# Attention: splitting maxima and scaling heads on GpSimd, laying out results by transfers

## The edit

The split of the maxima moves from VectorE to GpSimd, as three dependent operations in place of two. The results are not turned any more: the transfer queue copies the 16 rows of each head from `OT` to their place in `xo`, and the row of sums to DRAM. For each pair of groups the sums are read back as 128x32, inverted by VectorE in one operation, written to DRAM, and read back broadcast over the 16 rows of each head; GpSimd multiplies `xo` with them. Turning the heads (in the lead-in of the next batch and at the start of the MLP) is left out, so a batch has 8 pieces instead of 12. The output projection now waits for the last scaling of its batch. VectorE's inversion stands in its program at the last step of the group after a pair; for the last pair that is behind the batch's last group and ahead of the next batch's rotation.

```diff
-        PIECES = (("turn", 0), ("turn", 1), ("out", 0), ("out", 1), ("turn", 2), ("out", 2), ("out", 3), ("turn", 3),
-                  ("out", 4), ("out", 5), ("out", 6), ("out", 7))
+        PIECES = tuple(("out", n) for n in range(2 * NT))
...
+                for g in range(NG):
+                    k, w = divmod(g, 2)
+                    pairs = b * NG // 2 + k
+                    sp.wait_ge(ot_done, g + 1)
+                    if g == 0 and b:
+                        sp.wait_ge(o_proj, 2 * NT)
+                    for j in range(G):
+                        row = w * HW + j * HD
+                        sp.dma_start(xo[row:row + HD, k, :], OT[32 * j:32 * j + HD, :]).then_inc(ot_sent, 16)
+                    sp.dma_start(totals[pairs, w * G:(w + 1) * G, :], OT[HD::32, :]).then_inc(ot_sent, 16)
+                    if w:
+                        sp.wait_ge(ot_sent, OT_SENT * (b * NG + g + 1))
+                        sp.dma_start(sums[:], totals[pairs].rearrange("h (i x) -> (h i) x", x=32)).then_inc(sums_in, 16)
+                        sp.wait_ge(inverted, pairs + 1)
+                        sp.dma_start(inverses[pairs].rearrange("h (i x) -> (h i) x", x=32), sums[:]).then_inc(sums_out, 16)
+                        sp.wait_ge(sums_out, 16 * (pairs + 1))
+                        if pairs >= 1:
+                            sp.wait_ge(scaled, pairs)
+                        for h in range(2 * G):
+                            sp.dma_start(factors[h * HD:(h + 1) * HD, :], inverses[pairs, h].partition_broadcast(HD)).then_inc(factors_in, 16)
...
-                    if kind == "turn":
-                        if n == 0:
-                            pe.wait_ge(prev["o_done"], NG)
-                        for c in range(DT):
-                            mm = nc.tensor.transpose(out[:, c * P:(c + 1) * P], heads[:, n, c * P:(c + 1) * P], ident[:])
-                        mm.then_inc(h_turned, 1)
...
+                    if n == 0:
+                        pe.wait_ge(scaled, b * NG // 2)
...
-                    if kt == 1 and g >= 1:
-                        turn_results(g - 1)
...
+                    if b * NG + g >= 1:
+                        act.wait_ge(ot_sent, OT_SENT * (b * NG + g))
                     nc.scalar.activation(OT[:], psO[:], ACT.Copy).then_inc(ot_done, 1)
...
+                def invert_sums(k):
+                    dve.wait_ge(sums_in, 16 * (b * NG // 2 + k + 1))
+                    nc.vector.reciprocal(sums[:], sums[:]).then_inc(inverted, 1)
...
-                    if mk == NT - 1 and m < NG:
-                        keep_maxima(m)
-                    if kt == 1 and g >= 1:
-                        normalise(g - 1)
+                    if kt == NT - 1 and g >= 2 and g % 2 == 0:
+                        invert_sums(g // 2 - 1)
...
+            def split_maxima(pool, m):
+
+                pool.wait_ge(maxed, (m + 1) * G * NT)
...
+                hi, lo = (nm[:, m % 3].rearrange("p t (j x) -> p t j x", j=G)[:, :, :, x] for x in range(2))
+                nc.gpsimd.tensor_scalar(hi, mx[:, m % 3], -1.0, None, ALU.mult).then_inc(nm_high, 1)
+                pool.wait_ge(nm_high, b * NG + m + 1)
+                nc.gpsimd.tensor_tensor(rest[:], mx[:, m % 3], hi, ALU.add).then_inc(nm_rest, 1)
+                pool.wait_ge(nm_rest, b * NG + m + 1)
+                nc.gpsimd.tensor_scalar(lo, rest[:], -1.0, None, ALU.mult).then_inc(nm_done, 1)
+
+            def scale_heads(pool, k):
+
+                pool.wait_ge(ot_sent, OT_SENT * (b * NG + 2 * (k + 1)))
+                pool.wait_ge(factors_in, 16 * 2 * G * (b * NG // 2 + k + 1))
+                nc.gpsimd.tensor_tensor(xo[:, k, :], xo[:, k, :], factors[:], ALU.mult).then_inc(scaled, 1)
...
+                for m in range(NG):
+                    split_maxima(pool, m)
+                    if m >= 4 and m % 2 == 0:
+                        scale_heads(pool, m // 2 - 2)
+                for k in range(NG // 2 - 2, NG // 2):
+                    scale_heads(pool, k)
...
-                for t in range(NT):
-                    turn_heads(t)
                 project_out(0)
```

More of the change, by code:

```diff
@@ L953, in stage_experts, with stage_attention @@
         sp_.clear()
-def stage_attention(nc, X, ident, ident16, gate, results, ahead, late, ins):
+def stage_attention(nc, X, ident, ident16, gate, results, softmax_rows, ahead, late, ins):
     H, HD = 32, 16
@@ L992, in stage_attention @@
         Pr = sb("Pr", [P, NP_, 2, S])
-        Vgu, words, sign, shift, heads, xo, Wout, bout = (late.Vgu, late.words, late.sign, late.shift, late.heads, late.xo, late.Wout, late.bout)
+        Vgu, words, sign, shift, xo, Wout, bout = (late.Vgu, late.words, late.sign, late.shift, late.xo, late.Wout, late.bout)
         xn = Pr[:, 0:2].rearrange("p i w s -> p (i w) s")
@@ L1010, in stage_attention @@
         OT = sb("OT", [P, S])
-        rec = sb("rec", [P, NT, G])
+        factors = sb("factors", [P, S])
+        totals, inverses = softmax_rows
+        OT_SENT = 16 * (G + 1)
+        sums = sb("sums", [P, 32])
+        rest = sb("rest", [P, NT, G])
         ring = a_.ps("ring", [P, 3, S])
@@ L1068, in ring_order @@
                     order.append(("maxima", m - 1))
-                if kt == 1 and g >= 1:
-                    order.append(("results", g - 1))
             return order
@@ L1088, in batch @@
                 p_.sem(n) for n in ("proj", "v_proj", "v_done", "rot_done", "hi_done", "lo_done", "parts", "evac"))
-            scored, maxed, nm_done, nm_turned, nmT_done, st_done, exp_done, av_done, ot_done, o_turned, o_done = (
-                p_.sem(n) for n in ("scored", "maxed", "nm_done", "nm_turned", "nmT_done", "st_done", "exp_done", "av_done", "ot_done", "o_turned", "o_done"))
+            scored, maxed, nm_done, nm_turned, nmT_done, st_done, exp_done, av_done, ot_done = (
+                p_.sem(n) for n in ("scored", "maxed", "nm_done", "nm_turned", "nmT_done", "st_done", "exp_done", "av_done", "ot_done"))
             first = run == "first"
-            h_turned, xo_done, o_proj, biased, added = (None if first else p_.sem(n) for n in ("h_turned", "xo_done", "o_proj", "biased", "added"))
+            o_proj, biased, added = (None if first else p_.sem(n) for n in ("o_proj", "biased", "added"))
             readded, rstd_done = (p_.sem(n) if first else None for n in ("readded", "rstd_done"))
@@ L1116, in batch @@
             a_.sems.extend(p_.sems)
-            marks.append(dict(lo_done=lo_done, maxed=maxed, nmT_done=nmT_done, o_done=o_done, xo_done=xo_done, added=added, av_done=av_done,
-                              rot_done=rot_done, nm_done=nm_done, nm_turned=nm_turned, o_turned=o_turned, xn_done=xn_done, proj=proj,
+            marks.append(dict(lo_done=lo_done, maxed=maxed, nmT_done=nmT_done, added=added, av_done=av_done,
+                              rot_done=rot_done, nm_done=nm_done, nm_turned=nm_turned, xn_done=xn_done, proj=proj,
                               v_proj=v_proj, rstd_done=rstd_done, consts=consts))
@@ L1131, in claim @@
                         pe.wait_ge(marks[of]["nmT_done"], n + 1)
[L1132 to L1135, removed]
                     elif kind == "out":
@@ L1211, in project_out @@
                     out = claim(pe, (kind, n))
-                    if kind == "turn":
-                        if n == 0:
-                            pe.wait_ge(prev["o_done"], NG)
-                        for c in range(DT):
-                            mm = nc.tensor.transpose(out[:, c * P:(c + 1) * P], heads[:, n, c * P:(c + 1) * P], ident[:])
-                        mm.then_inc(h_turned, 1)
[L1218 to L1226, removed]
+                    t, w = divmod(n, 2)
+                    if b == 1 and n == 0:
+                        pe.wait_ge(wout_in, 32)
+                    if n == 0:
+                        pe.wait_ge(scaled, b * NG // 2)
+                    for c in range(DT):
+                        mm = nc.tensor.matmul(out[:, 0:WIDE], xo[:, c, t * P:(t + 1) * P], Wout[:, c, w * WIDE:(w + 1) * WIDE],
+                                              start=(c == 0), stop=(c == DT - 1))
+                    mm.then_inc(o_proj, 1)
                 def score(g, kt, n):
@@ L1274, in values @@
                     mm.then_inc(av_done, 1)
[L1276 to L1281, removed]
                 def project_first():
@@ L1379, in keep_parts @@
                         nc.scalar.activation(dst[s][:, 8 * f:8 * f + 8, t * P:(t + 1) * P], psP[f], ACT.Copy).then_inc(evac, 1)
-                def keep_heads(t):
-                    act.wait_ge(h_turned, t + 1)
-                    nc.scalar.activation(xo[:, :, t * P:(t + 1) * P], bank(("turn", t)).rearrange("p (c k) -> p c k", c=DT), ACT.Copy).then_inc(xo_done, 1)
                 def send_maxima(g):
@@ L1453, in on_scalar @@
                             nc.scalar.activation(Pr[:, i % NP_], psT[:, i % 2], ACT.Exp).then_inc(exp_done, 1)
-                        piece = piece_at(s, 2 * pair + 1, ob)
```

(32 more changed lines are left out.)

## The computation

```python
q = (x @ Wq).reshape(b, n, N_HEADS, HEAD_DIM)
k, v = jnp.split(ctx @ Wkv, 2, axis=-1)
...
q = apply_axial_rope(q, pos_map)
k = apply_axial_rope(k, ctx_pos_map)
scale = 1.0 / np.sqrt(HEAD_DIM).astype(np.float32)
logits = jnp.einsum('bqhd,bkhd->bhqk', q, k) * scale
w = jax.nn.softmax(logits, axis=-1)
attn = jnp.einsum('bhqk,bkhd->bqhd', w, v)
attn = attn.reshape(b, n, N_HEADS * HEAD_DIM)
return attn @ Wout + bout
```

## Where the time went without the edit

| | before |
|---|---|
| time, median of 3 runs | 1692.96 us (1692.91 to 1693.02) |
| span of the profiled execution | 1691.7 us |
| TensorE busy (PE) | 1473.8 us, 87% |
| VectorE busy (DVE) | 1365.7 us, 81% |
| ScalarE busy (ACT) | 928.6 us, 55% |
| GpSimd busy (POOL) | 660.0 us, 39% |
| mean transfer rate | 78 GB/s |

### Its profile

How to read it: one execution, slowest core, us unless ns; L and a number is a source line. 1 busy time by engine, 2 the same in 40 slices (tenths; PEclk the granted TensorE clock), 3 DMA queues, 4 the chain that set the end, 5 groups by cost and what they waited for, 6 DMA issues and landing times. The chain is left out here.

```text
span 1691.7 us, 20364 instructions
## 1 busy us (share of the span) xinstructions
PE 1473.8 (87%) x6524; PEld 610.1 (36%) x6524; DVE 1365.7 (81%) x2010; ACT 928.6 (55%) x1237; POOL 660.0 (39%) x442
## 2 busy tenths in 40 slices
PE   5887997997765887889989998999899888999998
PEld 1332433432223432433344334333433333343433
DVE  6999989999998975899867976897688599656554
ACT  4756666575336200557665765676467543646464
POOL 3999999999971614200010010000000233334343
PEclk8899999999797899879999999999999999999999
DMA  7355465455639983410001000000100400000000
GB/s 254 117 146 148 137 154 146 138 150 160 149 100 245 230 170 112 168 47 1 1 1 48 1 1 25 12 1 1 35 1 2 104 1 1 25 1 25 1 25 26
DMA packets 65255, 131.50 MB, mean 78 GB/s; under 512 B 11376, under 2 KB 11376, under 8 KB 64384
## 3 DMA queue, kind: packets, MB, share of 16 engines
q1 hardware_dynamic: 53104, 104.07, 21.6%
q0 software_dynamic: 7168, 25.17, 6.5%
q10 hardware_dynamic: 4880, 0.95, 0.3%
HBM read 134.11 MB, written 12.85 MB: 87 GB/s over the span
## 5 line engine op out<-in xcount | busy, mean ns | idle before, releaser
L1628 DVE TENSOR_REDUCE att_mx<-att_ring 128x1 f32<-128x512 f32 x512 | 322.4, 684 | 40.6 <-PE att_ring L1236 35.1
L372 POOL TENSOR_TENSOR ssm_dBu<-ssm_du,ssm_BC 128x1024 f32<-128x1024 f32 x128 | 304.5, 2385 | 16.9 <-DVE ssm_du L408 16.9
L1453 ACT ACTIVATE att_Pr<-att_psT 128x1024 f32<-128x1024 f32 x256 | 248.9, 1023 | 87.1 <-PE att_psT L1262 83.9
L267 PE MATMUL ssm_psY<-ssm_hC,ident 128*128 128x512 f32 x512 | 254.8, 627 | 37.0 <-POOL ssm_hC L379 20.5
L336 ACT ACTIVATE ssm_dA<-ssm_delta,ssm_negA 128x512 f32<-128x512 f32 x256 | 165.3, 682 | 165.2 <-DVE ssm_hC L428 163.8
L1802 POOL TENSOR_TENSOR mlp_both<-mlp_first,mlp_third 128x512 f32<-128x512 f32 x88 | 127.1, 1444 | 224.3 <-DVE mlp_first L2036 117.2
L2036 DVE SCALAR_TENSOR_TENSOR mlp_first<-mlp_psQ,mlp_s_gu,mlp_first 128x512 f32<-128x512 f32 x176 | 131.7, 748 | 99.1 <-ACT mlp_first L1922 88.9
L473 DVE TENSOR_TENSOR_SCAN ssm_dA<-ssm_dA,ssm_dBu 128x512 f32<-128x512 f32 x148 | 178.4, 1218 | 17.8 <-ACT ssm_dA L336 13.8
L1236 PE MATMUL att_ring<-att_KT,att_QT 64*128 64x512 f16 x512 | 167.3, 389 | 12.8 <-DVE att_mx L1628 5.1
L267 PEld LDWEIGHTS ssm_psY<-ssm_hC,ident 128*128 128x128 f32 x512 | 96.1, 197 | 187.4 <-issue 94.8
L1852 PE MATMUL mlp_psD<-mlp_Wd,mlp_hT 128*128 128x512 f32 x352 | 157.5, 592 | 0.4 <-DVE mlp_Wd L2005 0.4
(11 more groups left out here) (286 smaller groups left out, 2286.4 us busy)
## 6 DMA issues: line engine op xcount, KB each, us to landing
ssm_BC<-bc_rows SPq DMA_DIRECT2D x128, 512.0 KB, 4.8
moe_W<-in_masksT POOLq DMA_DIRECT2D x32, 512.0 KB, 9.1
late_words<-in_gate_upT SPq DMA_DIRECT2D x32, 176.0 KB, 3.8
X<-in_x SPq DMA_DIRECT2D x4, 1024.0 KB, 10.9
rows<-moe_XP SPq DMA_DIRECT2D x4, 1024.0 KB, 15.9
out_x<-X SPq DMA_DIRECT2D x3, 1024.0 KB, 4.2
mlp_Wd<-in_downT SPq DMA_DIRECT2D x8, 352.0 KB, 9.7
ssm_ctxP<-in_ctxT SPq DMA_DIRECT2D x4, 512.0 KB, 12.3
```

What stands on the lines that cost most here:

```text
L267: nc.tensor.matmul(psY[:, w, :], ident[:], hC[:, w, g % RC, :], start=False, stop=(n == DS - 1)).then_inc(summed, 1)
L372: nc.gpsimd.tensor_tensor(dBu[:, g % RB], du[:, b % 2, hh * W:(hh + 1) * W, :], BC[:, g % RING, 0, :].unsqueeze(1).broadcast_to([P, W, S]) ...
L1453: nc.scalar.activation(Pr[:, i % NP_], psT[:, i % 2], ACT.Exp).then_inc(exp_done, 1)
L1628: nc.vector.tensor_reduce(mx[:, m % 3, qt, row_order(j)], bank(("score", i)), AX.X, ALU.max).then_inc(maxed, 1)
```

## Forecast, written ahead of the run

The prediction took TensorE to limit steady groups at 10.7 us, in place of VectorE's 11.82; 28 (steady) + 14 (lead-ins) - 9 (batch changes) - 5 (end) = 28 us saved, so 1665 us, between 1648 and 1684.

## Timing with the edit

About level: a run takes 0.33% more time than it did.

The changed kernel takes 1698.85 us (median of 20 runs, 1695.11 to 1709.01), the kernel before 1694.38 us beside it (20 runs, 1692.22 to 1700.09): a ratio of 1.0033, interval 1.0022 to 1.0044. It is slower by about 4.5 us; 28 us less had been forecast.

A forecast was written before the change was run, and what follows sets the result against it.

The forecast's parts named there:

- the exposed chain: Batch changes and end of attention: waiting on transfers of sums and factors costs 9 us at three changes, 5 us at the end.
- the last groups of a batch: End of each batch: ScalarE's exponentials pace it, so nothing is gained; no loss was counted.
- The gains: Steady groups save 28 us in four batches; lead-ins of three batches save 14 us.
- A steady group at 10.7 us, limited by TensorE: Steady attention: VectorE's pace of 11.82 us a group falls to 10.7, TensorE then limiting; 1.1 us saved a group.
- 6.5 groups a batch: Steady attention: 1.1 us saved on some 6.5 full groups a batch, 28 us in four batches.
- Nothing gained at the end of a batch: Last groups of a batch: ScalarE's exponentials set the pace, so the change gains nothing there.
- GpSimd's lateness: Every group: three dependent operations reach TensorE a microsecond late; with small transfers at 3.8 us, 1708 us; slower had chance 0.08.
- A lead-in of the next batch shorter by 14 us in sum: Lead-in of three batches: four turns of the heads leave, an estimated 4.7 us a batch, 14 us.
- A loss of 3 us at each batch change: Batch change: VectorE waits for the last sums before rotating keys, two transfers of 2.3 us; 3 us, three times, 9 us.
- A chain of 11 us at the end: After the last group: four transfers, inversion and scaling exposed, about 11 us instead of 2.5; costs 5 us after savings.
- the 3.5 promised: Start of the MLP: the stage after attention saves about 3.5 us of turning.

## Afterwards

### Why the prediction was wrong

The main cause: the results of a batch now reach the output projection through a chain of issued transfers, which lies open where a batch ends. At three batch changes VectorE waits in its program order for the last sums, and that made these changes 16.7 us longer. With the inversion put behind the next batch's first rotation, and nothing else moved, the kernel took 1679.5 us instead of 1698.9, 14.7 us less than the kernel before. Ahead of the MLP the same chain stands open to its end: 18.1 us from the last result to the first matmul, before 5.7. With the round trip left out for every batch's last pair (its heads are then scaled by other factors) this fell to 9.5 us and the kernel took 1670.6 us. Beside these 29 us stands a collision of GpSimd's split with VectorE's decoding: the stretch in which they meet took 11.9 us more than before, and with the decoding moved one step later in VectorE's program the kernel took 1686.4 us, 12.4 us less than the changed one. Gains of 35 us were real, and 41 us of waits and slower clock were put in their place. What the two moves, of the inversion and of the decoding, give together was not run.

Two steps of the forecast failed. It put the exposed chain at 14 us (9 at the three changes, 5 ahead of the MLP, its savings set off); it cost 27.3 us. And it put the last groups of a batch at nothing; they cost 11.9 us between the sixth and the seventh result. The gains, put at 42 us (28 in the steady groups, 14 in the lead-ins), were 33.3 us, 1.1 us of them between the seventh and the eighth result. So 28 us less became 5.9 us more in the traces.

Point by point:

- A steady group at 10.7 us, limited by TensorE: right, 10.73 us against 11.82, and TensorE is busy for all of the 10.73 us (the trace models the ends of its matmuls). VectorE stands close behind: with 0.43 us of splitting given back to it a group rose by 0.3 us, to 11.03. Before, where the forecast named VectorE alone as the pace, TensorE idled only 0.19 of 11.82 us; 0.8 of the 1.1 us came with the work on the results, which left both engines. But the gain was counted on 6.5 groups a batch, 28 us; the trace shows 21.6 us in the five intervals between the first six results.
- Nothing gained at the end of a batch, where ScalarE sets the pace: this step failed, for it left out a loss. Between the sixth and the seventh result VectorE decodes weight words while GpSimd splits the eighth group's maxima, and GpSimd's three operations take 3.6 us there instead of 1.0. TensorE, which turns the maxima next, waits 2.6 us in each batch. In two of the four batches its granted clock was 0.58 and 0.50 of 2.4 GHz behind that wait (821.2 to 825 us and 1303 to 1309 us; 0.50 is the lower of its two levels, 1.2 GHz), and the stretch lost 4.0 and 5.1 us there against 2.6 in the others, compared with the run in which decoding stood later and the stretch took 9.47 us. The forecast had GpSimd's lateness only as a way to a slower kernel in every group; in the steady groups it cost nothing.
- A lead-in of the next batch shorter by 14 us in sum, without the turning of the heads: 10.6 us.
- A loss of 3 us at each batch change, where VectorE waits for the last sums: the wait was right, its size failed. The rotation of the next keys was forecast 2.7 us later and came 3.9 us later at the change from the third batch to the fourth, because the time of issuing was not counted (2.9 us for five small transfers, each copy 0.6 us, one behind the other, and the sums are read back only behind all five), though landing was quicker than assumed: the sums were at VectorE 1.8 us after the issue of their read, for which 2.3 us had been put. The rest was not foreseen: TensorE, left idle for 5.8 us, came back at a granted clock of 0.57 (0.59 at the next change), and GpSimd's additions, held up behind the last scaling, made two normalised tiles take 2.2 to 3.0 us in place of 1.0. The additions seem to weigh little: with the round trip left out they still stretched the two tiles to 2.4 us, and a change took 12.9 us, at full clock, against 12.4 with the inversion moved and nothing stretched. So a change, from a batch's last result to the fourth turned row tile of the next, cost 5.6 us on average, not 3.
- A chain of 11 us at the end, 5 us in sum: here too the size failed. The chain, from the end of the copy of the last results to the end of the scaling, takes 14.1 us; the MLP gave back 1.7 us of the 3.5 promised, and its first sixteen matmuls, behind a stop of TensorE of 18.2 us, took 8.98 us where the same sixteen took 7.27 before. In sum the end cost 10.7 us.

The end in the timeline of the kernel before, and of the kernel after (below the dots), from the last result to the MLP's first matmul:

```profile
1317.65 0.60 ACT L1395 ACTIVATE att_OT<-att_psO 128x512 f32<-128x512 f32 x1 [1.19 <-PE att_psO L1272]
1323.37 3.65 PE L1808 MATMUL mlp_psD<-ident,late_heads 128*128 128x128 f32 x16 [4.41 <-PEq L67]
...
1317.88 0.60 ACT L1391 ACTIVATE att_OT<-att_psO 128x512 f32<-128x512 f32 x1 [1.19 <-PE att_psO L1283]
1318.50 2.41 SPq L1187 DMA_DIRECT2D late_xo<-att_OT  x4
1320.95 0.52 SPq L1188 DMA_DIRECT2D totals<-att_OT  x1
1322.66 0.34 SPq L1191 DMA_DIRECT2D att_sums<-totals  x1
1324.44 0.35 DVE L1497 RECIPROCAL att_sums<-att_sums 128x32 f32<-128x32 f32 x1 [18.15 <-DMA att_sums<-totals]
1324.82 0.34 SPq L1193 DMA_DIRECT2D inverses<-att_sums  x1
1326.29 3.56 SPq L1198 DMA_DIRECT2D att_factors<-inverses  x8
1331.35 1.26 POOL L1632 TENSOR_TENSOR late_xo<-late_xo,att_factors 128x512 f32<-128x512 f32 x1 [19.66 <-DMA att_factors<-inverses]
1336.00 8.98 PE L1808 MATMUL mlp_psD<-late_Wout,late_xo 128*128 128x512 f32 x16 [18.20 <-PEq L67]
```

Issuing four copies and eight broadcasts takes 2.41 and 3.56 us of it, and the results that were to be turned (0.7 us on TensorE before) are ready 14.1 us after ScalarE has kept them. In mid-batch the same chain hides behind the next group, and costs nothing.

That GpSimd was held until VectorE's operation ended, and not merely slowed, is in the timeline: its operation of 0.31 us took 1.00 us and ended 0.17 us after VectorE's. The Trainium skill, "SBUF — State Buffer", section "Who interferes with whom", says that GpSimd shares a port pair with VectorE, which VectorE uses with two inputs in SBUF or in a two-port mode, and that whoever issues first holds it for the whole instruction while the other "fully blocks"; this trace agrees, with 1.00 us for 0.31. The third of VectorE's operations there reads two tiles; the mode of the first two is not in the trace.

### What to carry to other kernels

Work that is moved from a busy engine to a chain of transfers is free only where other work covers the whole chain; count it once at every end of a batch or a stage, with the time of issuing each transfer, and ask which engine stands in program order in front of its last link. Put the wait for such a chain behind the work that the same engine has ready: here that one move was worth 19 us. And when work goes to GpSimd, look for what VectorE does in SBUF at that moment, not only for whether GpSimd has time.

### What the runs showed of the hardware that was not expected

- Issuing a copy of 16 rows of 2 KB took the transfer queue's engine 0.6 us (four in 2.41 us), a broadcast of one row to 16 partitions 0.45 us (eight in 3.56 us; at batch changes eight took 3.85 and 4.62 us), a 128x32 copy 0.34 us.
- GpSimd's 128x16 operations took 0.23 to 0.31 us alone and 0.76 to 1.66 us beside VectorE's decoding; VectorE in its turn took 3.04 us for two 128x512 tiles that need 1.00 us, beside GpSimd's additions. The row maxima, read from PSUM, ran 0.64 us apart (10.22/16) whether GpSimd worked or not, and its scaling took 1.27 us beside them and 1.26 us alone.
- After standing still for 5.8 us TensorE was granted 0.57 of its clock over the next 4.3 us (0.50, its lower level, for most of them); after a stop of 2.6 us it kept 1.00 in two batches and had 0.58 and 0.50 in the two others. What tells these apart stays open.
